# Reordering a software-pipelined attention and feed-forward kernel: two pairs of score banks, a ring of three, new orders on all engines, straight code

## Chip, cores and metric

The kernel runs on one core of a Trainium2 chip. The metric is the device time of one execution in microseconds (us); lower is better. TensorE is called PE below, VectorE DVE, ScalarE ACT, GpSimd POOL and SyncE SP.

## What is computed

For each of 32 batch rows of 256 tokens and 512 channels, `x` gets a gated cross attention and then a gated feed-forward part with quantised matmuls. Cut to what matters:

```
# attention: queries from x, keys and values from the context and x
xn = layernorm(ctx, gm, bm); ln = layernorm(layernorm(x), gl, bl)
q = ln @ Wq;  k, v = split(concat([xn, ln], tokens) @ Wkv)     # 8 heads of 64, 512 keys, 256 queries
attn = softmax(q @ k.T * 8)
x = x + tanh(g_xattn) * ((attn @ v) @ Wout)
# feed-forward: w1, w2 rounded to -1, 0, 1; activations rounded to 8 bits by row
h = quant(layernorm(x)) @ quant(w1).T                          # 2048 channels
h = silu(depthwise_conv3(h) + conv_b)
x = x + tanh(g_ffn) * (quant(h) @ quant(w2).T)
```

## The kernel before

Everything of the attention is held as a high and a low 16-bit part, so each product is three matmuls (`split`, lines 466 to 473). One batch row passes through these stages, each a function of one engine with the row `b` as its argument:

- layer norms: `ctx_moments` and `x_moments` (DVE), `ctx_deviation` and `x_deviation` (POOL), `ctx_norm` and `x_norm` (ACT), transposes `ctxT` and `xT` (PE), `kv_affine` and `kv_hi` (ACT), `kv_lo` (POOL);
- projections `k`, `q`, `v` (PE), each drained by ACT (high part) and then DVE (low part, `k_lo_`, `q_lo_`, `v_lo_`);
- eight units of scores `s` = 0 to 7, a unit being two heads by 128 queries: `sim` (PE), `scores_max` (DVE), `exp` and `sums_scale` (ACT), `sums_inverse` (DVE), `probs_hi` or `probs_split` (ACT), and the low part by `probs_lo` (DVE, units 0, 2, 3, 5, 7) or `probs_lo_pool` (POOL, units 1, 4, 6). SP transposes both parts by DMA. `pv` (PE) takes two units at a time, `out_hi` (ACT) and `out_lo` (DVE) drain it;
- `wo` (PE), `residual`, `x1_moments`, `first_scale`, `first_cast` (DVE), `x1_deviation` (POOL), `x1_norm` and `first_round` (ACT);
- eight parts `j` of the hidden channels: `f1` (PE), `product` (DVE), `middle_tap` (POOL), `taps` (DVE, four instructions), then `silu` (ACT) four times, `channel_max` twice and `second_scale` (DVE), `amax` and `second_scales` (PE), `scale_rows` (ACT), `hidden_scaled` (POOL) and `second_quant` (DVE) four times, `f2` (PE), `result` (DVE), `store` (SP).

Each engine has its own program and they meet at counting semaphores alone. What an engine does in one iteration `t`, and in which order, is written out by hand in its `iteration(t, par)`; a call with `t - 4` works on the row that entered four iterations ago. An engine never passes over a call that waits. `live(t, lag)` leaves out rows that don't exist. `iterations` (line 303) writes iterations 0 to 5 and 30 to 36 out straight and runs 6 to 29 as a loop of two iterations a pass, that is twelve passes.

PSUM has eight banks: one for `pv`, two for the one pair of score banks `sim_ps`, and a ring of five, `gen`, that all other matmul groups share. `USES` lists the 29 groups of a row's worth of work in PE's order, with the semaphore that tells that the group's bank has been read; group n waits until group n - 5 has been read (`bank_free`, line 290).

The weights are prepared in the first iterations: the projections are loaded in iteration 1's place on SP, split by ACT (`projections_hi`) and DVE (`projections_lo`); `w1` and `w2` are then loaded, their magnitudes summed by ACT, and rounded by eight POOL instructions (`add_magic`, `take_magic`, lines 1324 to 1338) that stand in one piece ahead of POOL's iteration 2. PE transposes them ahead of its iteration 3 while DVE copies 32 tiles (`weight_tiles`).

Of the kernel before, what the change touches and what calls it, by code (L numbers as in the profile page):

```python
# [29 lines left out]
P = 128  # L30
# [18 lines left out]
GEN = 5  # L49
SIMS = 1  # L50
LAST = B + 5
LOOP0, LOOP1 = 6, B - 2
WEIGHTS = 3


def build(nc, x, ctx_in, g_xattn, g_ffn, Wq, Wkv, Wout, gm, bm, gl, bl, w1, conv_w, conv_b, w2, out):
    with ExitStack() as stack:
# [195 lines left out]

        def silus(i):

            return z[:, 2 * i:2 * i + 2, :, :].rearrange("p j n c -> p j c n")
# [5 lines left out]
        def due(count):  # L262
# [6 lines left out]
            ("f1", 1, 4, sig.u_ready, FCH, 2), ("f1", 2, 4, sig.u_ready, FCH, 3), ("f1", 3, 4, sig.u_ready, FCH, 4),  # L269
            ("ctxT", 0, 1, sig.zT_ready, 8, 2), ("f1", 4, 4, sig.u_ready, FCH, 5), ("ctxT", 1, 1, sig.zT_ready, 8, 4),  # L270
            ("f1", 5, 4, sig.u_ready, FCH, 6), ("k", 3, 2, sig.k_lo, DT, 4), ("f1", 6, 4, sig.u_ready, FCH, 7),
            ("v", 2, 2, sig.v_lo, KT, 3), ("q", 1, 2, sig.q_lo, 2, 2), ("v", 3, 2, sig.v_lo, KT, 4),
            ("f2", 0, 5, sig.out_ready, TT, 1), ("xT", 0, 1, sig.zT_ready, 8, 6), ("xT", 1, 1, sig.zT_ready, 8, 8),
            ("f1", 7, 4, sig.u_ready, FCH, 8), ("f2", 1, 5, sig.out_ready, TT, 2), ("v", 0, 1, sig.v_lo, KT, 1),
            ("wo", 0, 3, sig.x1_ready, TT, 1), ("wo", 1, 3, sig.x1_ready, TT, 2), ("v", 1, 1, sig.v_lo, KT, 2),
            ("q", 0, 1, sig.q_lo, 2, 1), ("amax", 0, 4, sig.am2_ready, 1, 1), ("k", 0, 1, sig.k_lo, DT, 1),
            ("k", 1, 1, sig.k_lo, DT, 2), ("s2", 0, 4, sig.sc2_ready, 1, 1), ("d1", 0, 3, sig.dq1_ready, 1, 1),
            ("k", 2, 1, sig.k_lo, DT, 3), ("f1", 0, 3, sig.u_ready, FCH, 1), ("pad", 29, None, None, 0, 0),
# [63 lines left out]
        def _(sp):  # L342
# [79 lines left out]
            def iteration(t, par):  # L422
                if live(t, 3):
                    transpose_lo(t - 3, 5)
                    load_residual(t - 3)
                    transpose_hi(t - 3, 6)
                    transpose_lo(t - 3, 6)
                    transpose_hi(t - 3, 7)
                    transpose_lo(t - 3, 7)
                if live(t, 2):  # L430
                    transpose_hi(t - 2, 0)
                if live(t, 0):
                    load_ctx(t)
                if live(t, 2):
                    transpose_lo(t - 2, 0)
                if live(t, 5):
                    store(t - 5, 0, 1 - par)
                if live(t, 2):
                    transpose_hi(t - 2, 1)
                    transpose_lo(t - 2, 1)  # L440
                    transpose_hi(t - 2, 2)
                if live(t, 5):
# [3 lines left out]
                if live(t, 0):  # L446
                    load_x(t)
                if at(t, 0):
                    constants()
                if live(t, 2):  # L450
# [3 lines left out]
                if live(t, 3):  # L454
                    quant_transpose(t - 3)
                if live(t, 2):
                    transpose_lo(t - 2, 4)
                    transpose_hi(t - 2, 5)

            iterations(sp, iteration, weights)  # L460
# [4 lines left out]
        def _(pe):  # L465
# [9 lines left out]
            def mean(i):  # L475

                pe.wait_ge(sig.wabs_ready, 2 * i + 2)
                for part in range(2):
# [4 lines left out]
            def weights(t):  # L483
                if t == 0:
                    pe.wait_ge(sig.const_ready, 1)
                if t != WEIGHTS:
                    return

                n = 0
                for b in range(WEIGHTS):  # L490
                    for use, part, lag, reader, per_row, count in USES:
                        if lag is not None and b - lag >= 0:
                            pe.wait_ge(reader, per_row * (b - lag) + count)
# [67 lines left out]
            def k(b, j):  # L561
                if at(b, 0):
                    pe.wait_ge(sig.proj_lo, 2)
# [7 lines left out]
            def q(b, part):  # L571
                if at(b, 0):
                    pe.wait_ge(sig.proj_lo, 1)
# [9 lines left out]
            def v(b, j):  # L583
                if at(b, 0):
                    pe.wait_ge(sig.proj_lo, 2)
# [63 lines left out]
            def iteration(t, par):  # L649
                if live(t, 4):  # L650
                    f1(t - 4, 1)
                    f1(t - 4, 2)
                    f1(t - 4, 3)
                if live(t, 1):
                    ctxT(t - 1, 0)
                if live(t, 4):
                    f1(t - 4, 4)
                if live(t, 2):
                    sim(t - 2, 0)
                if live(t, 1):  # L660
                    ctxT(t - 1, 1)
                if live(t, 4):
                    f1(t - 4, 5)
                if live(t, 2):
                    k(t - 2, 3)
                if live(t, 3):
                    pv(t - 3, 2, 1 - par)
                if live(t, 4):
                    f1(t - 4, 6)
                if live(t, 2):  # L670
                    sim(t - 2, 1)
                if at(t, 2):
                    mean(0)
                if at(t, 2):
                    mean(1)
                if live(t, 2):
                    v(t - 2, 2)
                    q(t - 2, 1)
                    sim(t - 2, 2)
                    v(t - 2, 3)  # L680
                if live(t, 5):
# [771 lines left out]
```

## Time and profile before

| | |
|---|---|
| median of 3 runs | 2374.59 us (2370.26 to 2375.68) |
| the profiled execution, its time | 2366.4 us |
| its span, first to last instruction | 2364.6 us |
| granted TensorE clock, mean | 0.947 of full |
| busy: PE, DVE, ACT, POOL | 2053.6, 2124.4, 1664.7, 1262.9 us |

A row of the profile names source line, engine, operation and tiles. Times inside the profile are counted from the first instruction. Where an instruction is held up inside its engine, the hold shows as a longer duration and not as idle time, so the spread between the shortest, median and mean duration of one form is to be read beside the busy time. DVE instructions that follow each other overlap by some 0.08 us, so the distance between two starts is what one costs.

### The profile page before, as it was taken

Reading aid. Unit: us, or ns where it says so; the run is one execution under the profiler, and the core shown is the slowest. Engines: PE = TensorE matmul, PEld = TensorE weight load, DVE = VectorE, ACT = ScalarE, POOL = GpSimd, SP = SyncE. Lnnn points to the kernel's source line nnn. Section 1 sums busy time; section 2 is a strip of 40 time slices with the busy share of each in tenths; the row PEclk is TensorE's granted clock in tenths of the full one; section 3 lists DMA queues with packets and bytes.
Section 4 is the critical chain, followed back from the end, with each engine's and each line's share of the span. In section 5 each row is a group of like instructions: output and inputs, shape, how many; then the busy total and the mean of one; then the engine's idle time right before and its main releaser. Section 6 shows DMA issues by size and latency. Waiting matters only on the chain.

```text
span 2364.6 us, 46557 instructions
## 1 busy us (share of the span) xinstructions
PE 2053.6 (87%) x13896; PEld 1134.4 (48%) x13896; DVE 2124.4 (90%) x3595; ACT 1664.7 (70%) x3242; POOL 1262.9 (53%) x1264
## 2 busy tenths in 40 slices
PE   3599899999898999989899998989899899999755
PEld 1255454455454545455454545545454555554332
DVE  2278999999898999989899998989999899999987
ACT  4568777877677787777778677777877777777530
POOL 1624656455555544565555456555545655655455
PEclk9699999999999999999999999999999999999976
DMA  7145455544545554554555445455544545553330
GB/s 249 29 96 104 94 99 103 95 92 101 90 95 96 107 90 95 98 94 96 95 107 93 92 94 97 97 95 106 93 93 97 94 97 102 100 103 68 81 65 20
DMA packets 621773, 225.57 MB, mean 95 GB/s; under 512 B 584672, under 2 KB 584672, under 8 KB 621024
## 3 DMA queue, kind: packets, MB, share of 16 engines
q1 hardware_dynamic: 618928, 214.04, 47.3%
q10 hardware_dynamic: 2608, 8.39, 0.9%
q8 instruction: 147, 2.41, 0.4%
q14 instruction: 90, 0.74, 0.1%
HBM read 62.96 MB, written 16.78 MB: 34 GB/s over the span
## 4 chain that ended last, share of the span: by engine, by line
PE 44%; DVE 33%; issue 14%; POOL 3%; ACT 3%; DVEq 1%; DMA 1%; SPq 0%; POOLq 0%; ACTq 0%
PE gen L470 8%; PE gen L471 8%; PE gen L472 8%; DVE p_split L1077 7%; DVE late L1147 6%; PE gen L645 5%; PE gen L636 5%; DVE nmax L1062 4%; PE sim_ps L522 4%; DVE late L1141 3%; PE pv_ps L538 3%; DVE late L1132 3%; DVE late L1151 2%; DVE v_l L1089 1%; POOL late L1374 1%
## 5 line engine op out<-in xcount | busy, mean ns | idle before, releaser
L778 ACT ACTIVATE probs<-sim_ps,nmax 128x512 f32<-128x512 f32 x512 | 346.6, 682 | 189.0 <-DVE nmax L1062 183.2
L1357 POOL TENSOR_SCALAR late<-late,cw,cb 128x256 f32<-128x256 f32 x512 | 386.9, 766 | 131.7 <-DVE late L1141 98.8
L1380 POOL TENSOR_TENSOR kvT_l<-zT,kvT_h 128x512 f16<-128x512 f32 x128 | 171.3, 1339 | 471.2 <-ACT kvT_h L831 471.2
L790 ACT ACTIVATE p_split<-probs,rinv 128x512 f16<-128x512 f32 x320 | 213.8, 718 | 264.4 <-DVE rinv L1069 264.4
L1374 POOL TENSOR_TENSOR late<-late,sc 128x1024 f32<-128x1024 f32 x128 | 313.1, 2458 | 133.5 <-ACT sc L862 133.5
L636 PE MATMUL gen<-xqT,wT 128*128 128x256 bf16 x2048 | 283.1, 293 | 81.6 <-issue 72.7
L1062 DVE TENSOR_REDUCE nmax<-sim_ps 128x2 f32<-128x1024 f32 x256 | 310.6, 1213 | 46.9 <-PE sim_ps L522 45.8
L1077 DVE SCALAR_TENSOR_TENSOR p_split<-probs,rinv,p_split 128x512 f16<-128x512 f32 x320 | 327.3, 1063 | 1.1 <-ACT p_split L790 1.1
L645 PE MATMUL gen<-wT,late 128*128 128x512 bf16 x1024 | 253.1, 387 | 33.2 <-DVE late L1132 21.1
L636 PEld LDWEIGHTS gen<-xqT,wT 128*128 128x128 bf16 x2048 | 205.6, 105 | 153.6 <-issue 103.3
L1147 DVE SCALAR_TENSOR_TENSOR late<-late,cw 128x256 f32<-128x256 f32 x512 | 260.5, 548 | 0.0
L1141 DVE TENSOR_TENSOR late<-gen,dq 128x512 f32<-128x512 f32 x256 | 172.4, 680 | 76.6 <-PE gen L636 58.1
L470 PE MATMUL gen<-kvT_h,wkv_h 128*128 128x512 f16 x512 | 201.9, 394 | 42.6 <-DVE late L1141 42.6
L1151 DVE SCALAR_TENSOR_TENSOR late<-late,cw 128x256 f32<-128x256 f32 x512 | 237.0, 501 | 0.0
L470 PE MATMUL gen<-wkv_h,kvT_h 128*128 128x512 f16 x512 | 199.7, 390 | 36.8 <-POOL kvT_l L1380 22.8
L1387 POOL TENSOR_TENSOR p_split<-probs,p_split 128x1024 f16<-128x1024 f32 x96 | 204.3, 2128 | 6.8 <-ACT p_split L802 6.8
L471 PE MATMUL gen<-kvT_l,wkv_h 128*128 128x512 f16 x512 | 201.3, 393 | 0.0
L472 PE MATMUL gen<-kvT_h,wkv_l 128*128 128x512 f16 x512 | 200.8, 392 | 0.0
L472 PE MATMUL gen<-wkv_h,kvT_l 128*128 128x512 f16 x512 | 199.1, 389 | 0.0
L471 PE MATMUL gen<-wkv_l,kvT_h 128*128 128x512 f16 x512 | 199.0, 389 | 0.0
L538 PE MATMUL pv_ps<-pT,v_h 128*64 128x256 f16 x2048 | 195.0, 278 | 1.3 <-DVE oT_l L1083 1.3
L1132 DVE TENSOR_SCALAR late<-late 128x1024 bf16<-128x1024 f32 x128 | 174.5, 1365 | 10.5 <-POOL late L1374 10.5
(131 smaller groups left out, 4584.9 us busy)
## 6 DMA issues: line engine op xcount, KB each, us to landing
cin<-in_ctx SPq DMA_DIRECT2D x32, 512.0 KB, 3.7
xin<-in_x SPq DMA_DIRECT2D x32, 512.0 KB, 4.1
late<-in_x SPq DMA_DIRECT2D x32, 512.0 KB, 4.2
out<-late SPq DMA_DIRECT2D x64, 256.0 KB, 2.0
pT<-p_split SPq DMA_TRANSPOSE x512, 3.2
late<-in_L_ffn_w ACTq DMA_DIRECT2D x1, 4096.0 KB, 19.1
wT<-in_L_xattn_Wkv SPq DMA_DIRECT2D x1, 2048.0 KB, 12.0
late<-in_L_ffn_w ACTq DMA_DIRECT2D x1, 2048.0 KB, 8.3
```

What stands on the lines that cost most here:

```text
L470: nc.tensor.matmul(ps, lh, rh, start=(i == 0), stop=False)
L471: nc.tensor.matmul(ps, lh, rl, start=False, stop=False)
L472: mm = nc.tensor.matmul(ps, ll, rh, start=False, stop=(i == n - 1))
L636: mm = nc.tensor.matmul(bank("f1", j)[:, i * S:(i + 1) * S], w1T[:, d, c], xqT[:, d, :], start=(d == 0), stop=(d == DT - 1))
L645: mm = nc.tensor.matmul(bank("f2", j), hq[:, c // 2, j * P:(j + 1) * P, c % 2], w2T[:, c, :], start=(c == 0), stop=(c == CT - 1))
L778: nc.scalar.activation(probs[:, s % 2, h, :], sim_ps[:, s % SIMS, h, :], ACT.Exp, bias=nmax[:, s % 2, h:h + 1], scale=1.0, accum_out=psums ...
L1062: nc.vector.tensor_reduce(nmax[:, s % 2, :], sim_ps[:, s % SIMS, :, :], AX.X, ALU.max, negate=True).then_inc(sig.max_ready, 1)
L1077: lo = nc.vector.scalar_tensor_tensor(p_split[:, s % 2, 1, part], probs[:, s % 2, h, :], rinv[:, s % 2, h:h + 1], p_split[:, s % 2, 0, par ...
L1147: nc.vector.scalar_tensor_tensor(y[:, c, :], u[:, j % 4, c % 2, 0:S], cw[:, c, 0:1], y[:, c, :], ALU.mult, ALU.add) \
L1151: nc.vector.scalar_tensor_tensor(y[:, c, :], u[:, j % 4, c % 2, 2:S + 2], cw[:, c, 2:3], y[:, c, :], ALU.mult, ALU.add) \
L1357: nc.gpsimd.tensor_scalar(y[:, c, :], u[:, j % 4, c % 2, 1:S + 1], cw[:, c, 1:2], cb[:, c:c + 1], ALU.mult, ALU.add) \
L1374: nc.gpsimd.tensor_tensor(silus(i), silus(i), rows(), ALU.mult) \
```

## The change

- `GEN` 5 becomes 3 and `SIMS` 1 becomes 2: there are two pairs of score banks, and the ring has three banks, whose groups are listed in a new order. `sim` may now run one unit ahead of the `exp` that reads the other pair.
- The loop is gone: all 37 iterations are written out.
- The order of calls within an iteration is new on all five engines, and several calls move to another iteration (`f1` parts 1 to 6 and `product` parts 0 to 3 one earlier, `sim` 0 to 3 one earlier, `ctxT` one earlier, `f2` part 0 one earlier; POOL's `hidden_scaled`, `ctx_deviation`, `x_deviation`, `kv_lo` 2 and 3 and two `middle_tap` one iteration number later).
- The weight work is cut up. The eight rounding instructions move from POOL to DVE, singly between other calls of iterations 1 to 3. The loads start in iteration 0: `Wkv` first on SP, ahead of the context of row 0, and `w1`'s second half and `w2` first on ACT. The splitting goes projection by projection, the means one by one, and PE's weight transposes stand inside iteration 3, after `sim` 4 and 5.

No instruction of a row's work is added or taken away. The core of the diff:

```diff
-GEN = 5
-SIMS = 1
+GEN = 3
+SIMS = 2
 LAST = B + 5
-LOOP0, LOOP1 = 6, B - 2
...
         USES = [
...
+            ("v", 2, 2, sig.v_lo, KT, 3), ("xT", 0, 1, sig.zT_ready, 8, 6), ("q", 1, 2, sig.q_lo, 2, 2),
+            ("v", 3, 2, sig.v_lo, KT, 4), ("f1", 7, 4, sig.u_ready, FCH, 8), ("xT", 1, 1, sig.zT_ready, 8, 8),
+            ("f2", 1, 5, sig.out_ready, TT, 2), ("wo", 0, 3, sig.x1_ready, TT, 1), ("wo", 1, 3, sig.x1_ready, TT, 2),
+            ("v", 0, 1, sig.v_lo, KT, 1), ("k", 0, 1, sig.k_lo, DT, 1), ("k", 1, 1, sig.k_lo, DT, 2),
+            ("amax", 0, 4, sig.am2_ready, 1, 1), ("ctxT", 0, 0, sig.zT_ready, 8, 2), ("s2", 0, 4, sig.sc2_ready, 1, 1),
+            ("q", 0, 1, sig.q_lo, 2, 1), ("k", 2, 1, sig.k_lo, DT, 3), ("d1", 0, 3, sig.dq1_ready, 1, 1),
+            ("v", 1, 1, sig.v_lo, KT, 2), ("f1", 0, 3, sig.u_ready, FCH, 1), ("f1", 1, 3, sig.u_ready, FCH, 2),
+            ("f1", 2, 3, sig.u_ready, FCH, 3), ("f1", 3, 3, sig.u_ready, FCH, 4), ("ctxT", 1, 0, sig.zT_ready, 8, 4),
+            ("k", 3, 1, sig.k_lo, DT, 4), ("f1", 4, 3, sig.u_ready, FCH, 5), ("f2", 0, 4, sig.out_ready, TT, 1),
+            ("f1", 5, 3, sig.u_ready, FCH, 6), ("f1", 6, 3, sig.u_ready, FCH, 7), ("pad", 29, None, None, 0, 0),
         ]
...
-        def iterations(eng, iteration, weights=None):
+        def iterations(eng, iteration):
 
-            for t in range(0, LOOP0):
-                if weights:
-                    weights(t)
-                iteration(t, t % 2)
-            with eng.Fori(LOOP0, LOOP1, 2) as t:
-                iteration(t, 0)
-                iteration(t + 1, 1)
-            for t in range(LOOP1, LAST):
+            for t in range(LAST):
                 iteration(t, t % 2)
```

One iteration after the change on the three engines that matter most, in order; the number in brackets is the lag (`sim[2] 4` is `sim(t - 2, 4)`), and what is done once is marked with its iteration:

```
PE:   f2[5] 0,3; v[2] 2; xT[1] 0; q[2] 1; pv[3] 3; v[2] 3; f1[4] 7; sim[2] 4; sim[2] 5; (3: weight_transposes);
      xT[1] 1; f2[5] 1,0 1,1 1,2 1,3; wo[3] 0; pv[2] 0; wo[3] 1; v[1] 0; k[1] 0; k[1] 1; amax[4]; sim[2] 6; pv[2] 1;
      ctxT[0] 0; second_scales[4]; q[1] 0; (1: mean 0); k[1] 2; sim[2] 7; sim[1] 0; first_units[3]; v[1] 1;
      (1: mean 1); sim[1] 1; f1[3] 0, 1, 2; pv[2] 2; f1[3] 3; ctxT[0] 1; k[1] 3; f1[3] 4; f2[4] 0,0 0,1;
      sim[1] 2; sim[1] 3; f1[3] 5; f2[4] 0,2; f1[3] 6
DVE:  taps[4] 1; second_quant[5] 2, 3; sums_inverse[2] 0; k_lo_[2] 3; product[4] 4; taps[4] 2; product[4] 5;
      scores_max[2] 2; product[4] 6; out_lo[3] 2; sums_inverse[2] 1; result[5] 0; taps[4] 3; probs_lo[2] 0;
      scores_max[2] 3; v_lo_[2] 2; ctx_moments[0]; (1: projection_lo 2); q_lo_[2] 1; (2: add_magic 2); (3: take_magic 3);
      sums_inverse[2] 2; taps[4] 4; sums_inverse[2] 3; taps[4] 5; v_lo_[2] 3; product[4] 7; out_lo[3] 3;
      scores_max[2] 4; (3: weight_tiles); taps[4] 6, 7; result[5] 1; probs_lo[2] 2, 3; residual[3] 0; channel_max[4] 0;
      residual[3] 1; sums_inverse[2] 4; scores_max[2] 5; (2: add_magic 3); x1_moments[3]; channel_max[4] 1;
      v_lo_[1] 0; sums_inverse[2] 5; out_lo[2] 0; k_lo_[1] 0; (2: take_magic 1); second_scale[4]; k_lo_[1] 1;
      scores_max[2] 6; probs_lo[2] 5; first_scale[3]; x_moments[0]; (0: constants, projection_lo 0, 1); (1: mean_unit 0);
      sums_inverse[2] 6; q_lo_[1] 0; (1: add_magic 0); out_lo[2] 1; first_cast[3]; second_quant[4] 0;
      scores_max[2] 7; scores_max[1] 0; (1: take_magic 0); second_quant[4] 1; k_lo_[1] 2; sums_inverse[2] 7;
      v_lo_[1] 1; (1: mean_unit 1); scores_max[1] 1; (1: add_magic 1); product[3] 0, 1, 2; probs_lo[2] 7;
      (2: take_magic 2); product[3] 3; taps[3] 0
POOL: middle_tap[5] 6, 7; kv_lo[2] 2, 3; ctx_deviation[1]; x1_deviation[4]; probs_lo_pool[3] 4;
      hidden_scaled[5] 0, 1, 2, 3; probs_lo_pool[3] 6; middle_tap[4] 0, 1, 2; x_deviation[1]; middle_tap[4] 3;
      kv_lo[1] 0; middle_tap[4] 4, 5; probs_lo_pool[2] 1; kv_lo[1] 1
```

## Rows read from the trace of the kernel before

**Rows 1.** The page: busy us of the engines, and one queue's packets, MB, share

```profile
PE 2053.6 (87%) x13896; PEld 1134.4 (48%) x13896; DVE 2124.4 (90%) x3595; ACT 1664.7 (70%) x3242; POOL 1262.9 (53%) x1264
...
q8 instruction: 147, 2.41, 0.4%
```

**Rows 2.** Sums by stretch: two rows in the loop, one after it, the loop

```profile
core 0: us, PE busy (x) PEld busy (x) DVE busy (x) ACT busy (x) POOL busy (x), PEclk, DMA share, GB/s
...
1286.40:1357.50 71.10, 64.20 (x431) 35.88 (x430) 61.68 (x112) 51.60 (x104) 37.98 (x39) 0.93 0.52 94
1357.50:1425.70 68.20, 62.85 (x433) 34.55 (x432) 67.18 (x113) 51.24 (x102) 38.53 (x39) 0.97 0.49 97
...
2044.10:2112.20 68.10, 62.83 (x432) 34.55 (x431) 67.01 (x112) 51.23 (x102) 38.61 (x39) 0.97 0.48 97
458.30:1976.60 1518.30, 1383.34 (x9460) 766.14 (x9458) 1418.86 (x2444) 1131.94 (x2224) 842.78 (x858) 0.96 0.52 96
```

**Rows 3.** Timeline of DVE: an instruction of second_scale, once a row, rows 25 and 29

```profile
1976.58 0.42 DVE L1165 TENSOR_REDUCE am<-gen 128x2 f32<-128x256 f32 x1
...
2247.81 0.42 DVE L1165 TENSOR_REDUCE am<-gen 128x2 f32<-128x256 f32 x1
```

**Rows 4.** Waits between 460 and 2044 us: total, times, longest

```profile
PE gen L636 <- issue: 72.7, 22, 4.3
DVE late L1141 <- PE gen L636: 57.0, 18, 5.0
```

**Rows 5.** Groups of instructions: busy us, mean ns, idle before

```profile
L1077 DVE SCALAR_TENSOR_TENSOR p_split<-probs,rinv,p_split 128x512 f16<-128x512 f32 x320 | 327.3, 1063 | 1.1 <-ACT p_split L790 1.1
...
L1147 DVE SCALAR_TENSOR_TENSOR late<-late,cw 128x256 f32<-128x256 f32 x512 | 260.5, 548 | 0.0
...
L1151 DVE SCALAR_TENSOR_TENSOR late<-late,cw 128x256 f32<-128x256 f32 x512 | 237.0, 501 | 0.0
...
L1132 DVE TENSOR_SCALAR late<-late 128x1024 bf16<-128x1024 f32 x128 | 174.5, 1365 | 10.5 <-POOL late L1374 10.5
```

**Rows 6.** The same DVE lines: shortest/median/longest ns

```profile
L1077 DVE SCALAR_TENSOR_TENSOR p_split<-probs,rinv,p_split x320: 720/747/2896, 77.1 to 2268.0; 128x512 f16<-128x512 f32 x160
...
L1132 DVE TENSOR_SCALAR late<-late x128: 676/686/2892, 262.4 to 2353.7; 128x1024 bf16<-128x1024 f32 x128
...
L1147 DVE SCALAR_TENSOR_TENSOR late<-late,cw x512: 457/473/2705, 208.0 to 2333.1; 128x256 f32<-128x256 f32 x171
...
L1151 DVE SCALAR_TENSOR_TENSOR late<-late,cw x512: 468/473/1376, 209.8 to 2333.9; 128x256 f32<-128x256 f32 x171
```

**Rows 7.** Timeline from 1093 us: start, duration, instruction

```profile
1093.03 2.42 POOL L1374 TENSOR_TENSOR late<-late,sc 128x1024 f32<-128x1024 f32 x1
1093.11 2.89 DVE L1132 TENSOR_SCALAR late<-late 128x1024 bf16<-128x1024 f32 x1 [0.25 <-POOL late L1374]
```

**Rows 8.** Timeline of PE: two successive matmuls of 512 columns

```profile
1346.96 0.38 PE L470 MATMUL gen<-wkv_h,kvT_h 128*128 128x512 f16 x1
1347.17 0.38 PE L471 MATMUL gen<-wkv_l,kvT_h 128*128 128x512 f16 x1
```

**Rows 9.** The chain of work: start us, us, what

```profile
1003.38 1.43 PE pv_ps L538 x24
1007.54 0.75 PE sim_ps L522 x6
...
1032.47 0.85 PE gen L550 x4
```

**Rows 10.** Timeline of POOL: the first weight rounding, and what follows the eighth

```profile
78.82 3.68 POOL L1327 TENSOR_SCALAR late<-late,wscale 128x4096 f32<-128x4096 f32 x1 [18.69 <-DVE wscale L1012]
...
108.24 2.26 POOL L1380 TENSOR_TENSOR kvT_l<-zT,kvT_h 128x512 f16<-128x512 f32 x2
```

**Rows 11.** Timeline of DVE, the gap behind it

```profile
116.64 1.23 DVE L1062 TENSOR_REDUCE nmax<-sim_ps 128x2 f32<-128x1024 f32 x1 [23.82 <-PE sim_ps L522]
```

**Rows 12.** DMA issues: KB, us from issue to landing

```profile
wT<-in_L_xattn_Wkv SPq DMA_DIRECT2D x1, 2048.0 KB, 12.0
```

More of the change, by code:

```diff
@@ L481, in mean, with weight_transposes @@
                 mm.then_inc(sig.wsum_psum, 1)
[L483 to L487, printed above, removed]
+            def weight_transposes(t, used):
                 n = 0
[L490 to L493, printed above, removed]
+                for d in range(GEN):
+                    if free := slot_free(t, used + d):
+                        pe.wait_ge(*free)
                 pe.wait_ge(sig.w_rounded, 2)
@@ L1196, in iteration @@
-                if live(t, 4):
-                    product(t - 4, 3)
-                    taps(t - 4, 0)
+                    second_quant(t - 5, 3)
                 if live(t, 2):
-                    scores_max(t - 2, 0)
-                if live(t, 3):
-                    probs_lo(t - 3, 7)
+                    sums_inverse(t - 2, 0)
+                    k_lo_(t - 2, 3)
                 if live(t, 4):
                     product(t - 4, 4)
-                    taps(t - 4, 1)
+                    taps(t - 4, 2)
@@ L1206, in iteration @@
+                    product(t - 4, 5)
                 if live(t, 2):
-                    sums_inverse(t - 2, 0)
+                    scores_max(t - 2, 2)
                 if live(t, 4):
-                    taps(t - 4, 2)
+                    product(t - 4, 6)
+                if live(t, 3):
+                    out_lo(t - 3, 2)
                 if live(t, 2):
-                    scores_max(t - 2, 1)
+                    sums_inverse(t - 2, 1)
+                if live(t, 5):
+                    result(t - 5, 0, 1 - par)
@@ L1255, in iteration @@
                 if live(t, 2):
-                    scores_max(t - 2, 4)
                     probs_lo(t - 2, 2)
+                    probs_lo(t - 2, 3)
                 if live(t, 3):
@@ L1302, in iteration @@
                 if live(t, 2):
-                    sums_inverse(t - 2, 6)
+                    scores_max(t - 2, 7)
                 if live(t, 1):
-                    k_lo_(t - 1, 1)
+                    scores_max(t - 1, 0)
+                if at(t, 1):
+                    take_magic(0)
+                if live(t, 4):
+                    second_quant(t - 4, 1)
+                if live(t, 1):
                     k_lo_(t - 1, 2)
                 if live(t, 2):
-                    scores_max(t - 2, 7)
-                if at(t, 0):
-                    projections_lo()
+                    sums_inverse(t - 2, 7)
+                if live(t, 1):
+                    v_lo_(t - 1, 1, 1 - par)
+                if at(t, 1):
+                    mean_unit(1)
+                if live(t, 1):
+                    scores_max(t - 1, 1)
+                if at(t, 1):
+                    add_magic(1)
+                if live(t, 3):
+                    product(t - 3, 0)
+                    product(t - 3, 1)
+                    product(t - 3, 2)
+                if live(t, 2):
+                    probs_lo(t - 2, 7)
+                if at(t, 2):
+                    take_magic(2)
+                if live(t, 3):
+                    product(t - 3, 3)
+                    taps(t - 3, 0)
             iterations(dve, iteration)
@@ L1391, in iteration @@
                 if live(t, 5):
+                    middle_tap(t - 5, 6)
+                    middle_tap(t - 5, 7)
+                if live(t, 2):
+                    kv_lo(t - 2, 2)
+                    kv_lo(t - 2, 3)
+                if live(t, 1):
+                    ctx_deviation(t - 1)
+                if live(t, 4):
+                    x1_deviation(t - 4)
+                if live(t, 3):
+                    probs_lo_pool(t - 3, 4)
+                if live(t, 5):
+                    hidden_scaled(t - 5, 0)
+                    hidden_scaled(t - 5, 1)
                     hidden_scaled(t - 5, 2)
-                if live(t, 4):
-                    middle_tap(t - 4, 0)
+                    hidden_scaled(t - 5, 3)
                 if live(t, 3):
```

533 lines of the change are left out of this document (261 added, 272 removed).

## The prediction

> **What bounds the kernel now.** The page comes first: DVE is busy for 2124.4 us of the span and PE for 2053.6 us, POOL for hardly more than half [rows 1]. Averages over the whole span hide the fill and the drain, so the sums by stretch are next [rows 2]. In a row after the loop DVE is busy for 67.01 of 68.10 us: it is the bound there and has 1.1 us of idle time. In the loop, rows of two kinds alternate: one of 71.10 us with DVE busy for only 61.68 us, and one of 68.20 us with 67.18 us busy. A pass takes two iterations, so one of the two kinds holds the jump.
>
> Is DVE's busy time work? Four of its lines have a mean far above their median [rows 5, 6]. A timeline shows how: a `second_quant` that starts 0.08 us after a POOL `hidden_scaled` of 2.42 us takes 2.89 us where its median is 0.686 us [rows 6, 7]. It was held for 2.2 us, the rest of POOL's instruction. What is lost in this way is mean less median, times the count: `probs_lo` (1.063 - 0.747) x 320 = 101 us, `second_quant` (1.365 - 0.686) x 128 = 87 us, the two lines of `taps` (0.548 - 0.473) x 512 = 38 us and (0.501 - 0.473) x 512 = 14 us. That is 240 us, or 7.5 us a row. DVE's own work in a row is so 67.0 - 7.5 = 59.5 us.
>
> PE is the next bound. Matmuls of 512 columns start 0.216 us apart (0.21 in the two rows shown) [rows 8]; a row has 152 of them (`k` and `v` 96, `wo` 24, `f2` 32), 32.8 us, and 112 of half the size (`q` 48, `f1` 64), 12.1 us. Eight `sim` at 0.75 us, four `pv` at 1.43 us and four groups of transposes at 0.85 us add 15.1 us [rows 9], and three small groups about 1 us: 61 us. So no order brings a row under 61 us, and the sum below must stay above it.
>
> **The change, part by part.**
>
> The loop. From row 3 to row 25 there are 22 rows in 1518.3 us, 69.0 us each [rows 2]. From row 25 to row 29, in straight code, it is (2247.81 - 1976.58) / 4 = 67.8 us [rows 3]. PE's waits for nothing but its own sequencer come ahead of `f1`, 72.7 us in 22 pieces, and DVE's `product` waits for that `f1` for 57.0 us in 18 [rows 4]: this is the jump, as `f1` part 1 is PE's first call of an iteration. The term is 22 x (69.0 - 67.8) = 27 us. Its bounds are 0, if loading a straight program stalls as much, and 57 us, if all of DVE's wait comes back. I take 27, since POOL catches up in the pause and DVE is held less in such a row (61.68 us busy), so that most of the 57 is given back already. Loading speaks for little: the rows 25 to 29 are straight code, and the queue of instructions moves 2.41 MB for 46557 of them, 52 bytes each, so that the loop too reloads its body each pass [rows 1].
>
> The port orders. At stake are 7.5 us a row over some 29 full rows. In the new order DVE has, while POOL runs its four `hidden_scaled` in a row (4 x 2.42 = 9.7 us), mostly work on one SBUF operand: `scores_max` three times, `first_scale`, `x_moments`, drains of PSUM, `product`. POOL has its `middle_tap` and `kv_lo` beside DVE's `taps` still. POOL's slack is large: 38.6 of 68.1 us busy [rows 2], so it may be held without loss. But it is not clean: `probs_lo` 5, `first_cast` and `second_quant` 0 and 1 stand in the stretch of `hidden_scaled`. Bounds: nothing saved (0), and all of it (7.5 x 29 = 218 us, cut by PE's 61 us to 67.8 - 61 = 6.8 us a row, 197 us). I take half, 3.7 us a row, 107 us.
>
> By the Trainium skill (SBUF — State Buffer, Who interferes with whom) a DVE instruction with two SBUF inputs, or one in a two-port mode, and a GpSimd instruction exclude each other for a whole instruction, and the order of issue decides who waits. The trace agrees with its hold of 2.2 us [rows 7]. The same rule would make the unbroken stretch of `hidden_scaled` a place where nothing gets in between; that is the second rival below, which is priced from rows.
>
> Banks. Two pairs of scores let `sim` go ahead of `exp`. That is worth nothing by itself, as DVE and not the scores' chain is the bound. The ring's price is the loss of two banks: each of 29 groups a row waits for the group three before it, not five. In the new order `f1` 0, 1, 2 stand together, and `f1` 3, 4, 5 wait for `product` of DVE with `probs_lo` 7, `taps` and `second_quant` between them; `q` 1 waits for `result` 0. Behind such a wait PE holds `sim` and `pv`, and for `sim` waits the chain of DVE and ACT. With PE at 61 us and the row near 64 there are 3 us for all waits. Bounds: 0, and one wait of 1.2 us, about two DVE instructions (two `second_quant` at 0.69 us [rows 6]), at each of eight `f1`, 9.6 us a row. I take 0.7 us a row, 20 us, nearer the low end because `k`, `v` and `wo`, 152 - 32 = 120 matmuls in groups of twelve (2.6 us), stand between most `f1` and give DVE time.
>
> The fill. Now PE and DVE wait for POOL's eight roundings: they run from 78.82 to 108.24 us, 29.4 us, and only then comes `kv_lo` [rows 10]. DVE's `scores_max` waits 23.8 us of it [rows 11]. That goes. In its place DVE gets eight instructions of 4096 elements: at `second_quant`'s rate (1024 elements, 0.686 us [rows 6]) 4 x 0.686 x 8 = 22 us, at POOL's duration (3.68 us [rows 10]) 29 us, spread over iterations 1 to 3, where DVE is partly idle. An instruction of 2.7 us delays whatever stands behind it on DVE, `scores_max` and the drains, and PE after them. The context of row 0 stands behind `Wkv`, which takes 12.0 us to land [rows 12], with 6 MB of ACT's loads beside it; but `k` needs `Wkv` before anything else. Bounds: 35 us gained (the whole of 29.4 and an earlier start), 10 us lost. I take 20 gained: the 23.8 us less some of the 22 added that doesn't hide. SP's queue gets `Wq` and `Wout` behind `load_x`, in an iteration with no transposes: nothing. The 32 weight copies, with three banks and not five, stay bound by DVE: nothing. The drain: nothing, 10 us either way.
>
> The sum, against the profiled execution's own 2366.4 us (its span is 2364.6 us): 2366.4 - 27 - 107 + 20 - 20 = 2232 us. A row is then 67.8 - 3.7 + 0.7 = 64.8 us, above PE's 61. That execution is 8 us, 0.35%, below the median of the runs; I give 2236 us, between the sum and the sum shifted by those 8.
>
> **Rivals.**
>
> 1. The port waits nearly vanish (1.5 us a row remain), and the ring costs 0.3 us. For it: POOL is busy for 38.6 us, and DVE's four exposed lines cost about 320 x 0.66 + 128 x 0.60 + 1024 x 0.39 = 690 us, 21.6 us a row, at start distances 0.08 us under their medians. Together 60 us, which fits into 62 only without a gap. Time: 2366.4 - 27 - 6.0 x 29 + 9 - 20 = 2154 us. Chance 0.17.
>
> 2. The waits move and do not shrink. DVE's exposed instructions in the stretch of `hidden_scaled` (two halves of `probs_lo` 5, `first_cast`, two `second_quant`) each lose on average half of 2.42 us: 5 x 1.2 = 6 us, and `taps` 6 and 7 with `probs_lo` 2 and 3 beside `kv_lo` lose the remaining 1.5. For it: just such pairs lose now [rows 7], and both engines wait on semaphores set by ACT, so small shifts bring them together again. Time: 2366.4 - 27 + 20 - 20 = 2339 us. Chance 0.22.
>
> 3. Slower: the ring of three. PE waits at `f1` for `product` eight times a row for 1.2 us, 9.6 us. A row is then 61 + 9.6 = 70.6 us, 2.8 above now, and the time 2366.4 - 27 - 20 + 2.8 x 29 = 2401 us. It decides from 67.8 + 47 / 29 = 69.4 us a row, that is from 8.4 us of PE waits. Against it: DVE has a product ready 0.68 us after `f1` if it stands next in its order. Chance 0.13.
>
> 4. It does nothing: straight code stalls where the jump did, and the new orders are bound by DVE as the old. 2366 us. Chance 0.04.
>
> **How the numbers follow.** The forecast itself has 0.44. Its own range is 2190 to 2290: from 5 to 2 us saved a row. Cases 1 and 2 are faster too, so faster is 0.44 + 0.17 + 0.22 = 0.83; case 4 is 0.04, with 0.2% as what a measurement of this kernel can tell; slower is 0.13. The range is 2145 to 2355: it leaves out case 3, case 4 and the low tail of case 1.
>
> **What would show it.** The sums by stretch of a middle row: 64 to 65 us, DVE busy over 95% of it, no alternation. Mean less median of the four DVE lines: 120 us in all and not 240. No wait of PE for its sequencer ahead of `f1` longer than 1 us. PE's waits for `product`, the drains and `result`, ahead of its ring groups: under 4 us a row. No wait of DVE for `sim` over 10 us in the fill. The prediction is wrong if these four lines still lose 7 us a row, if PE is busy and waiting on DVE for more than 4 us a row, or if the fill is no shorter.

## The result, and the profile after

The changed kernel took 2356.31 us, the median of four runs (2351.26 to 2360.72), against 2375.14 us before on the same chip: a ratio of 0.9921, with a 95% interval of 0.9894 to 0.9948. It is faster by 0.8%, where 2236 us and a range of 2145 to 2355 us were forecast. The profiled execution has a span of 2349.5 us. Stretches of a trace are compared below with stretches of a trace, and times of whole kernels are medians.

The page of the changed kernel, busy time by engine:

```profile
PE 2030.2 (86%) x13896; PEld 1144.5 (49%) x13896; DVE 2212.2 (94%) x3603; ACT 1640.3 (70%) x3242; POOL 1197.3 (51%) x1256
```

DVE is busy for 88 us more than before [rows 1]. The eight rounding instructions, which are now its own, are 4 x 2.345 + 4 x 2.283 = 18.5 us of that, by these lines, whose fourth instruction each, on the tile `wT`, takes as long:

```profile
L1046 DVE TENSOR_SCALAR late<-late,wscale x3: 2344/2345/2346, 64.7 to 94.9; 128x4096 f32<-128x4096 f32 x3
```

```profile
L1050 DVE TENSOR_SCALAR late<-late x3: 2283/2283/2287, 68.1 to 126.8; 128x4096 f32<-128x4096 f32 x3
```

The other 69 us came without any work being added to a row. The sums by stretch of the changed kernel: two rows in the middle, and rows 3 to 25, the same rows as the loop's stretch before:

```profile
1124.30:1194.80 70.50, 62.69 (x432) 35.48 (x430) 67.76 (x112) 50.56 (x102) 36.98 (x40) 0.95 0.48 94
1194.80:1263.30 68.50, 62.02 (x432) 35.03 (x434) 67.54 (x112) 50.64 (x102) 37.21 (x40) 0.98 0.51 97
...
430.90:1956.30 1525.40, 1372.82 (x9462) 775.14 (x9462) 1487.06 (x2444) 1113.93 (x2223) 816.51 (x859) 0.97 0.49 96
```

A row takes 1525.4 / 22 = 69.3 us against 69.0 [rows 2]. DVE is idle for 1.7 us of it and not 4.5: (1518.3 - 1418.9) / 22 before. So the jump's idle time is gone, and DVE is busy in its place: 1487.1 us of these 22 rows against 1418.9 before. With what, the mean durations of the changed kernel's groups tell (busy us, mean ns, idle before):

```profile
L1105 DVE SCALAR_TENSOR_TENSOR p_split<-probs,rinv,p_split 128x512 f16<-128x512 f32 x320 | 282.0, 932 | 0.1
L1179 DVE SCALAR_TENSOR_TENSOR late<-late,cw 128x256 f32<-128x256 f32 x512 | 253.5, 536 | 0.0
L1175 DVE SCALAR_TENSOR_TENSOR late<-late,cw 128x256 f32<-128x256 f32 x512 | 226.1, 483 | 0.8 <-POOL late L1390 0.8
...
L1160 DVE TENSOR_SCALAR late<-late 128x1024 bf16<-128x1024 f32 x128 | 153.0, 1218 | 3.6 <-POOL late L1407 3.6
...
L1154 DVE CAST xq<-xq 128x1024 bf16<-128x1024 int16 x32 | 72.6, 2269 | 0.0
...
L1150 DVE TENSOR_SCALAR d<-un,wmean 128x2 f32<-128x2 f32 x32 | 69.8, 2180 | 0.0
...
L1145 DVE TENSOR_SCALAR un<-am 128x2 f32<-128x2 f32 x32 | 37.5, 1171 | 1.1
```

The first four lines are those of [rows 5]. Their medians are 0.748, 0.479, 0.477 and 0.683 us, so they are held for 59 + 29 + 3 + 68 = 159 us, where it was 240. The last three were no cost before: `first_cast` and the two instructions `un1` and `d1` of `first_scale`, which work on two numbers a partition. Their shortest and median durations in the changed kernel:

```profile
L1145 DVE TENSOR_SCALAR un<-am x32: 169/1128/2373, 170.9 to 2286.1; 128x2 f32<-128x2 f32 x32
```

```profile
L1150 DVE TENSOR_SCALAR d<-un,wmean x32: 211/2245/2248, 171.2 to 2288.6; 128x2 f32<-128x2 f32 x32
```

```profile
L1154 DVE CAST xq<-xq x32: 414/2506/2517, 173.8 to 2290.7; 128x1024 bf16<-128x1024 int16 x32
```

Unheld they take 0.17, 0.21 and 0.41 us. They are held for (1.171 - 0.169 + 2.180 - 0.211 + 2.269 - 0.414) x 32 = 154 us, 4.8 us a row. Here a median is no longer the unheld duration, as nearly every one of the 32 is held; the shortest has to be read. The timeline of the changed kernel shows the place, first POOL, then DVE:

```profile
1198.28 9.88 POOL L1407 TENSOR_TENSOR late<-late,sc 128x1024 f32<-128x1024 f32 x4 [3.34 <-ACT sc L869]
```

```profile
1198.75 1.22 DVE L1143 TENSOR_REDUCE am<-late 128x2 f32<-128x1024 f32 x1
1199.99 1.13 DVE L1145 TENSOR_SCALAR un<-am 128x2 f32<-128x2 f32 x1
1201.16 0.17 DVE L1147 RECIPROCAL s<-un 128x2 f32<-128x2 f32 x1
1201.24 2.25 DVE L1150 TENSOR_SCALAR d<-un,wmean 128x2 f32<-128x2 f32 x1
...
1205.95 2.50 DVE L1154 CAST xq<-xq 128x1024 bf16<-128x1024 int16 x1
1208.37 2.61 DVE L1160 TENSOR_SCALAR late<-late 128x1024 bf16<-128x1024 f32 x1
```

Here "held" means that an instruction has started but lasts longer than its shortest duration. POOL's four `hidden_scaled` follow each other without a gap. The reduction and the reciprocal pass beside them; `un1` waits for the end of the first, `d1` for the second, the cast for the fourth, and `second_quant` 0 for the `probs_lo_pool` behind it. In the old order `first_scale` stood ahead of `second_scale`, and so was over before `hidden_scaled` could start.

PE waits for DVE ahead of ring groups in two places of the changed kernel, (31.7 + 9.3) / 23 = 1.8 us a row, between 460 and 2044 us:

```profile
PE gen L471 <- DVE v_l L1117: 31.7, 23, 1.5
```

```profile
PE gen L643 <- DVE v_l L1117: 9.3, 23, 0.7
```

### The profile page after: what moved, and what is told of

It is laid out like the page before. It is cut to its first block and busy times, and to the rows that moved or that the text cites. A ratio compares the mean times of both kernels' runs of the same rounds, so it can differ in the third digit from the quotient of the medians.

```text
span 2349.5 us, 42544 instructions
## 1 busy us (share of the span) xinstructions
PE 2030.2 (86%) x13896; PEld 1144.5 (49%) x13896; DVE 2212.2 (94%) x3603; ACT 1640.3 (70%) x3242; POOL 1197.3 (51%) x1256
## 3 DMA queue, kind: packets, MB, share of 16 engines
q8 instruction: 114, 1.87, 0.3%
## 5 line engine op out<-in xcount | busy, mean ns | idle before, releaser
L1390 POOL TENSOR_SCALAR late<-late,cw,cb 128x256 f32<-128x256 f32 x512 | 333.6, 661 | 471.0 <-issue 209.9
L1413 POOL TENSOR_TENSOR kvT_l<-zT,kvT_h 128x512 f16<-128x512 f32 x128 | 192.2, 1511 | 248.8 <-ACT kvT_h L838 248.8
L1105 DVE SCALAR_TENSOR_TENSOR p_split<-probs,rinv,p_split 128x512 f16<-128x512 f32 x320 | 282.0, 932 | 0.1
L1420 POOL TENSOR_TENSOR p_split<-probs,p_split 128x1024 f16<-128x1024 f32 x96 | 216.4, 2254 | 123.9 <-ACT p_split L809 123.9
L804 ACT ACTIVATE probs<-probs,rinv 128x512 f32<-128x512 f32 x192 | 128.1, 714 | 194.1 <-DVE rinv L1097 194.0
L643 PE MATMUL gen<-wT,late 128*128 128x512 bf16 x1024 | 245.4, 383 | 18.7 <-DVE v_l L1117 10.8
L1179 DVE SCALAR_TENSOR_TENSOR late<-late,cw 128x256 f32<-128x256 f32 x512 | 253.5, 536 | 0.0
L520 PE MATMUL sim_ps<-k_h,q_h 64*128 64x512 f16 x512 | 103.7, 399 | 148.6 <-ACT probs L785 86.4
L1175 DVE SCALAR_TENSOR_TENSOR late<-late,cw 128x256 f32<-128x256 f32 x512 | 226.1, 483 | 0.8 <-POOL late L1390 0.8
L827 ACT ACTIVATE zT<-gen,affine 128x256 f32<-128x256 f32 x256 | 130.6, 567 | 133.1 <-PE gen L548 132.6
L471 PE MATMUL gen<-kvT_h,wkv_h 128*128 128x512 f16 x512 | 194.1, 379 | 2.5 <-POOL kvT_l L1413 1.7
```

Source lines behind the costliest of these rows:

```text
L471: nc.tensor.matmul(ps, lh, rh, start=(i == 0), stop=False)
L643: mm = nc.tensor.matmul(bank("f2", j), hq[:, c // 2, j * P:(j + 1) * P, c % 2], w2T[:, c, :], start=(c == 0), stop=(c == CT - 1))
L1105: lo = nc.vector.scalar_tensor_tensor(p_split[:, s % 2, 1, part], probs[:, s % 2, h, :], rinv[:, s % 2, h:h + 1], p_split[:, s % 2, 0, par ...
L1175: nc.vector.scalar_tensor_tensor(y[:, c, :], u[:, j % 4, c % 2, 0:S], cw[:, c, 0:1], y[:, c, :], ALU.mult, ALU.add) \
L1179: nc.vector.scalar_tensor_tensor(y[:, c, :], u[:, j % 4, c % 2, 2:S + 2], cw[:, c, 2:3], y[:, c, :], ALU.mult, ALU.add) \
L1390: nc.gpsimd.tensor_scalar(y[:, c, :], u[:, j % 4, c % 2, 1:S + 1], cw[:, c, 1:2], cb[:, c:c + 1], ALU.mult, ALU.add) \
```

## The experiments

All were timed beside the kernel before, in three groups; its median was 2371.1, 2371.6 and 2371.9 us in them and 2375.1 us in the measurement of the changed kernel. So a difference between medians of two groups is good to some 4 us only. Where a row's length is given it is that of rows 3 to 25, as above. A row's DVE time is split in three: idle time (the stretch less DVE's busy time), holds (mean less unheld duration by line), and the rest, which is its own work.

**The old orders in straight code.**

```diff
-            for t in range(0, LOOP0):
+            for t in range(LAST):
                 if weights:
                     weights(t)
                 iteration(t, t % 2)
-            with eng.Fori(LOOP0, LOOP1, 2) as t:
...
```

> The kernel before with its loop written out and nothing else changed. Theory A (the jump is worth what the straight rows at the end of before showed): rows 3 to 25 fall from 69.0 to 67.8 us, time about 27 us below before; DVE's idle time falls from 4.5 to about 1 us a row and its holds rise from 6.9 to about 9 us. Theory B (straight code pays elsewhere, as the rows of 70.5 us in the changed kernel suggest): rows alternate less regularly but their mean stays at 69, time within 5 us of before.

It took 2345.87 us, a ratio of 0.9896 (0.9879 to 0.9912). Rows 3 to 25, and the means of `probs_lo` and `second_quant`, in this kernel:

```profile
458.80:1956.20 1497.40, 1367.40 (x9418) 757.05 (x9461) 1474.00 (x2444) 1128.37 (x2224) 847.49 (x858) 0.98 0.49 98
```

```profile
L1072 DVE SCALAR_TENSOR_TENSOR p_split<-probs,rinv,p_split 128x512 f16<-128x512 f32 x320 | 354.4, 1147 | 1.3 <-ACT p_split L785 1.1 <-issue 0.2
...
L1127 DVE TENSOR_SCALAR late<-late 128x1024 bf16<-128x1024 f32 x128 | 217.5, 1701 | 12.7 <-POOL late L1369 12.7
```

A row is 68.1 us with 1.06 us idle: theory A, 25 us of the 27. This simplest part alone is faster than the whole change. The holds are the news. With 0.683 us as the unheld duration of `second_quant`, since its own median of 2.19 us in this kernel is that of a held one, they are (1.147 - 0.747) x 320 + (1.701 - 0.683) x 128 = 258 us on two lines, with 44 us of `taps` (means 0.539 and 0.493 us in this kernel) 302 us, 9.4 us a row. In the rows 3 to 25 DVE's idle time fell by 3.5 us a row and the row by only 0.95 us: some 2.5 us came back as holds. That POOL got ahead in the loop's pauses, and DVE met it less, fits this but was not tested by itself. DVE's own work is so 68.1 - 1.1 - 9.4 = 57.6 us.

**The new orders in the loop.** The changed kernel with iterations 6 to 29 as a loop of two again.

> The changed kernel with the loop over iterations 6 to 29 put back. Theory A (in the new orders DVE has 1.7 us of idle time a row, so a jump of some 5 us on one engine costs up to 3 us a pass): 12 passes, 20 to 35 us above the changed kernel. Theory B (the jump is absorbed, since the two pairs of score banks and the phase shift between the engines' iterations give cover): within 5 us of the changed kernel.

2411.57 us, 55 us above the changed kernel and 1.0186 (1.0136 to 1.0236) of before. Its four runs spread from 2400 to 2425 us, so the 55 us are good to some 10 us. Its rows 3 to 25:

```profile
430.20:2013.80 1583.60, 1390.58 (x9418) 780.91 (x9464) 1495.04 (x2444) 1118.83 (x2223) 801.83 (x859) 0.95 0.48 93
```

A row is 72.0 us, with 4.0 us idle. Theory A in kind, but twice as dear as thought: 2.65 us a row, 5.3 us a pass in these rows, and 55 / 12 = 4.6 us a pass over the whole. In the new orders the loop would have made the change a loss.

**The two tiny instructions, by column.**

```diff
-                nc.vector.tensor_scalar(d1[:, :], un1[:, :], wmean[:, 0:1], None, ALU.mult).then_inc(sig.d1_ready, 1)
+                for tt in range(TT):
+                    d = nc.vector.tensor_scalar(d1[:, tt:tt + 1], un1[:, tt:tt + 1], wmean[:, 0:1], None, ALU.mult)
+                d.then_inc(sig.d1_ready, 1)
```

and `un1` in the same way.

> The changed kernel with the two tiny instructions of first_scale (un1, d1, 128x2) issued as two instructions of one element a partition each. Theory A (they are held by hidden_scaled because an instruction of two elements from SBUF takes both ports, one of one element can't): they last 0.17 to 0.21 us each, 3 us a row come free; less two more instructions of 0.1 us and what other DVE instructions lose in their place, 40 to 85 us below the changed kernel. Theory B (any DVE instruction that reads SBUF is held, or the row is bound by PE): the holds stay at 1.1 and 2.2 us, no gain over 5 us.

2228.26 us, 0.9398 (0.9381 to 0.9415) of before and 128 us below the changed kernel. The instructions in this kernel, `un1`, `d1` and the cast:

```profile
L1146 DVE TENSOR_SCALAR un<-am x64: 142/149/154, 170.9 to 2163.9; 128x1 f32<-128x1 f32 x64
```

```profile
L1153 DVE TENSOR_SCALAR d<-un,wmean x64: 193/199/206, 171.2 to 2164.3; 128x1 f32<-128x1 f32 x64
```

```profile
L1158 DVE CAST xq<-xq x32: 418/633/2668, 174.0 to 2165.6; 128x1024 bf16<-128x1024 int16 x32
```

With one element each, not one of 128 instructions is held. The cast is held less too: its mean falls from 2.27 to 0.84 us, 46 us in all, which theory A didn't count, and that is why the gain is larger than its 40 to 85 us. DVE now reaches the cast late in POOL's second `hidden_scaled` and not in its fourth, as a row from the middle shows, POOL and then DVE:

```profile
1133.53 10.52 POOL L1411 TENSOR_TENSOR late<-late,sc 128x1024 f32<-128x1024 f32 x4 [3.34 <-ACT sc L869]
```

```profile
1135.24 0.21 DVE L1146 TENSOR_SCALAR un<-am 128x1 f32<-128x1 f32 x2
...
1138.36 0.63 DVE L1158 CAST xq<-xq 128x1024 bf16<-128x1024 int16 x1
1138.91 2.89 DVE L1164 TENSOR_SCALAR late<-late 128x1024 bf16<-128x1024 f32 x1
```

A row is 65.3 us. By the Trainium skill (VectorE: DVE Perf Modes, Mode 2×_2P) an instruction such as `tensor_scalar`, with a single tensor input and with source and destination in SBUF, reads the tensor through both ports if its outermost dimension that isn't one is even, or odd and equal in source and destination; one number a partition has no such dimension. The trace agrees: two elements are held for up to 2.2 us and one is never.

**d1 alone.** The same with `un1` left as it was.

> The changed kernel with d1 alone by column, un1 as it was. Theory A (each is held for what is left of the POOL instruction that runs: 2.0 us for d1, 1.0 us for un1): 50 to 85 us below the changed kernel, un1 still at 1.1 us. Theory B (once one goes, the next two-port instruction meets the same POOL instruction, so the hold only passes on): under 20 us, with the cast or second_quant held longer.

2315.93 us, 0.9755 (0.9734 to 0.9776), 40 us below the changed kernel. The lines of `un1` and the cast in this kernel:

```profile
L1145 DVE TENSOR_SCALAR un<-am x32: 169/1126/2372, 171.6 to 2251.1; 128x2 f32<-128x2 f32 x32
```

```profile
L1156 DVE CAST xq<-xq x32: 417/2080/2094, 174.7 to 2255.1; 128x1024 bf16<-128x1024 int16 x32
```

Between the theories. `d1`'s 2.0 us a row are free, but the cast is still held for 1.7 us, and DVE's idle time rises to (1501.4 - 1446.3) / 22 = 2.5 us. Freeing `un1` as well brings 88 us more, though it is held for 32 us in all: the cast's mean falls with it from 1.93 to 0.84 us, another 35 us, and DVE's idle time from 2.5 to 1.8 us a row, another 23 us. Holds don't add up: each shifts what meets POOL next.

**The columns in the old orders.** Both by column, on the old kernel in straight code.

> The kernel before in straight code, with un1 and d1 issued by column too. Theory A (the columns are worth 128 us only because the new order puts first_scale beside hidden_scaled; in the old one the tiny instructions lasted 0.17 and 0.21 us): within 5 us of the straight kernel before, 2346 us, perhaps 6 us above for two more instructions a row. Theory B (tiny two-port instructions cost the other engine something wherever they stand): at least 20 us below it.

2341.04 us, 0.9857 (0.9835 to 0.9880), 5 us below the straight kernel, with the same 68.1 us a row. Theory A: in the old orders the two tiny instructions cost nothing that their form could cure.

**hidden_scaled on an eighth.** The other tokens' hidden values stay unscaled.

```diff
-                nc.gpsimd.tensor_tensor(silus(i), silus(i), rows(), ALU.mult) \
+                nc.gpsimd.tensor_tensor(silus(i)[:, :, :, 0:32], silus(i)[:, :, :, 0:32], rows()[:, :, :, 0:32], ALU.mult) \
```

> The changed kernel with hidden_scaled on 32 of 256 tokens only (the other tokens of the hidden layer stay unscaled): POOL's instruction falls from 2.4 to about 0.4 us, all else is as it was. Theory A (the row is bound by DVE and its holds, of which hidden_scaled makes about 7 of 10 us a row): a row falls from 69.3 to 62 to 64 us, 170 to 210 us below the changed kernel. Theory B (PE with its ring of three is just behind at 68 us): a row stays above 67 us, less than 50 us below, and DVE's idle time rises by what the holds give back.

2137.35 us, 0.9015 (0.9000 to 0.9030), 219 us below the changed kernel. Rows 3 to 25:

```profile
411.10:1784.20 1373.10, 1317.96 (x9418) 759.73 (x9460) 1350.55 (x2443) 1111.90 (x2223) 647.73 (x859) 1.00 0.54 106
```

`d1` in its old form and the cast, in this kernel:

```profile
L1150 DVE TENSOR_SCALAR d<-un,wmean x32: 207/208/300, 171.0 to 2082.4; 128x2 f32<-128x2 f32 x32
```

```profile
L1154 DVE CAST xq<-xq x32: 416/418/428, 173.7 to 2083.9; 128x1024 bf16<-128x1024 int16 x32
```

Neither is held once POOL's instruction is short (0.46 us), with their form and place as they were. A row of 62.4 us with three banks in the ring: PE keeps up. Only POOL's 7.7 us of work a row went, and PE and ACT did all theirs. Theory A, a little beyond its bounds.

**The cast on ACT,** in two kernels: with `un1` and `d1` by column, and alone.

```diff
+                act.wait_ge(sig.xi_ready, TT * (b + 1))
+                nc.scalar.activation(xq[:, :, :], xi, ACT.Copy).then_inc(sig.xq_ready, 1)
...
-                    first_cast(t - 3)
```

> The kernel with un1 and d1 by column, and first_cast moved to ACT behind first_round. Theory A (DVE is the bound): 0.35 us of work and 0.4 us of hold a row leave it, 15 to 25 us below 2228. Theory B (ACT's order is tight there; one more instruction of about 1 us ahead of probs_split 6 and exp 7 holds up the scores' chain and DVE waits): 0 to 30 us above 2228.

> The changed kernel with first_cast on ACT, and un1 and d1 as they were. Theory A (each hold is a price of its own): the 2.0 us of the cast and its 0.35 us of work come free, un1 and d1 stay held, 50 to 75 us below the changed kernel's 2356. Theory B (a row falls only when the instructions ahead of the cast are free as well, since POOL's next hidden_scaled catches whatever comes): under 25 us.

With the columns: 2163.28 us, 0.9113 (0.9093 to 0.9132), the best kernel of the study, 65 us below the columns alone and far beyond the 15 to 25 of theory A. Alone: 2268.18 us, 0.9576 (0.9555 to 0.9598), 88 us below the changed kernel, above theory A's 50 to 75, with `un1` and `d1` held as before. Rows 3 to 25, and the same stretch of the timeline as above, in the kernel with both cures:

```profile
412.90:1798.50 1385.60, 1318.77 (x9418) 760.47 (x9460) 1341.68 (x2466) 1131.01 (x2245) 837.07 (x859) 1.00 0.54 105
```

```profile
1173.84 0.21 DVE L1148 TENSOR_SCALAR un<-am 128x1 f32<-128x1 f32 x2
1174.09 0.17 DVE L1151 RECIPROCAL s<-un 128x2 f32<-128x2 f32 x1
1174.17 0.32 DVE L1155 TENSOR_SCALAR d<-un,wmean 128x1 f32<-128x1 f32 x2
...
1176.96 0.90 DVE L1166 TENSOR_SCALAR late<-late 128x1024 bf16<-128x1024 f32 x1
```

From `un1` to `second_quant` 0 DVE now needs 3.1 us and not 8.4. Why the cast's 0.8 us a row are worth 65 us can be read from `second_quant`, in the kernel with the columns alone and in the one with both:

```profile
L1164 DVE TENSOR_SCALAR late<-late 128x1024 bf16<-128x1024 f32 x128 | 162.7, 1294 | 3.6 <-POOL late L1411 3.6
```

```profile
L1166 DVE TENSOR_SCALAR late<-late 128x1024 bf16<-128x1024 f32 x128 | 105.7, 847 | 5.8 <-POOL late L1411 5.8
```

With the cast gone, `second_quant` 0 starts 3.1 us behind `un1` and not 3.7: it then meets the end of POOL's second instruction and is held for 0.2 us, where it met the start of the third and was held for 2.2 us. That is 57 us less on this line, beside the cast's own 27 us, and theory A didn't count it. A row is 63.0 us, PE and DVE are both busy for 60 to 61 us of it, and the granted clock is 1.00.

**The same two cures in the old orders.** Straight code, columns and cast on ACT, but the old orders and banks.

> The old orders and banks in straight code, with un1 and d1 by column and first_cast on ACT: all that made the new orders fast, without them. Theory A (in the old orders the cast wasn't held, so only its 0.35 us of work a row leave DVE, and holds of 9.6 us a row stay): 2325 to 2341 us, so that the new orders with three banks are worth some 165 us once the three small instructions are cured. Theory B (the cast on ACT is worth as much in the old orders): below 2300 us.

2369.78 us, 0.9995 (0.9984 to 1.0006), 29 us above the columns alone: neither theory. Rows 3 to 25, and DVE's longest wait between 460 and 1950 us:

```profile
461.90:1977.70 1515.80, 1372.15 (x9418) 756.07 (x9461) 1465.67 (x2466) 1149.39 (x2245) 853.37 (x858) 0.98 0.49 96
```

```profile
DVE k_l L1086 <- ACT k_h L832: 29.6, 22, 1.4
```

A row is 68.9 us; DVE is busy for 0.5 us less and idle for 1.3 us more than with the columns alone. The cast stands on ACT right ahead of the drain of `k` 0, for whose low part DVE now waits 1.3 us a row; in the kernel with the columns alone it doesn't wait for that drain. The new orders and banks, with the cures, are so 2370 - 2163 = 207 us better than the old with the same, or 178 us better than the best kernel in old orders. Some 30 us of either are the shorter fill (row 0's `second_scale` at 224.6 and at 254 to 255 us).

**d1 placed later.** In the changed kernel, in its old form, `d1` is a call of its own behind `second_quant` 1.

> The changed kernel with d1 in its old form of two elements, but placed behind second_quant 1, when hidden_scaled is over or nearly so. Theory A (place and form are two cures for one hold): d1 lasts 0.21 us and the time is near the 2316 us of d1 by column, 2295 to 2335. Theory B (PE's first_units then comes late and product 0 waits for its dq1): within 10 us of the changed kernel, with DVE's idle time up.

2433.49 us, 1.0269 (1.0247 to 1.0290): 77 us above the changed kernel. `d1` and a wait of this kernel between 430 and 1950 us:

```profile
L1152 DVE TENSOR_SCALAR d<-un,wmean x32: 214/217/2079, 177.5 to 2377.1; 128x2 f32<-128x2 f32 x32
```

```profile
PE gen L612 <- DVE d L1152: 156.5, 21, 7.5
```

The hold is cured (median 0.217 us), but PE stands at `first_units` for 7.5 us a row, with `v` 1, `sim` 1 and all `f1` queued behind it, and DVE's idle time rises to (1580.5 - 1450.1) / 22 = 5.9 us, most of it for the high part of `v` 1, which comes late from PE by way of ACT. Theory B in kind, but its bound was 10 us.

**The rounding back on POOL.** The eight calls leave DVE and stand in one piece in POOL's iteration 2.

> The changed kernel with the eight rounding instructions of the weights back on POOL in one piece in its iteration 2, behind kv_lo 2, 3 and ctx_deviation 1. Theory A (the piecewise placing on DVE makes the shorter fill: row 0's second_scale at 223.5 us against 254.6): 15 to 30 us above the changed kernel. Theory B (the fill is shorter because row work starts an iteration earlier, and the rounding is hidden either way): within 8 us.

2374.68 us, 1.0009 (0.9998 to 1.0020), 18 us above the changed kernel. The first instruction of `second_scale` that reads `amax`, row 0, in the kernel before, in the changed kernel and in this one:

```profile
254.61 0.42 DVE L1165 TENSOR_REDUCE am<-gen 128x2 f32<-128x256 f32 x1
```

```profile
223.48 0.42 DVE L1193 TENSOR_REDUCE am<-gen 128x2 f32<-128x256 f32 x1
```

```profile
242.77 0.41 DVE L1184 TENSOR_REDUCE am<-gen 128x2 f32<-128x256 f32 x1
```

Theory A: 19 us in the fill. Of the 31 us by which row 0 is ahead of its 254.6 us before, 12 are left for the new orders and the earlier loads; these two weren't separated.

Not tried: the new orders with five banks in the ring, for which PSUM's eight leave a single pair of score banks. By the order of calls this would lock up, with `sim` 5 directly behind `sim` 4 and `sim` 0 of the next row ahead of work that its release needs; no run shows it. So the three banks have no price of their own here, only the bound that the row of 62.4 us sets.

## Why the prediction was wrong

- **The bound.** Right: DVE, by its busy time including holds, in both kernels. Its own work was put at 59.5 us and is 57.6, since 7.5 us of holds a row was the mean over loop and straight rows, and straight rows, from which the busy time was taken, have 9.4.
- **The loop.** 27 us were forecast and 25 measured in the old orders, with the idle time and the returning holds as the prediction described them. That it is worth 55 us in the new ones wasn't foreseen. Straight code didn't stall for its loading: in the old orders its rows up to row 25 take 67.9 to 68.4 us each. The prediction's 2.41 MB of instructions left out a second queue of 0.74 MB; without the loop the two move 1.87 + 0.84 = 2.71 MB and not 3.15, so its conclusion stands.
- **The port orders.** This is the step that failed, with its term of 107 us. On the four lines that it named, the forecast half of 240 us came nearly true: 302 us in straight old code against 159 us, a gain of 143 us. But three instructions that the sum held at nothing took 154 us. The prediction put `first_scale` as a whole among the "work on one SBUF operand" that passes beside `hidden_scaled`. That holds for its reduction of 1.2 us, not for the two instructions of 0.2 us behind; the prediction had itself named two-port instructions as a second kind that is held, and didn't sort `first_scale` by it. `first_cast` it saw and didn't price in its likeliest case. Holds in straight code went so from 9.4 to 9.8 us a row, and nothing was left of the term. That the cause is these instructions beside `hidden_scaled` is shown from both sides: cured by column and with the cast on ACT the same orders take 2163 us, and left as they are beside a short `hidden_scaled` 2137 us. Of the 193 us that the first saves, about 154 us are their holds, and most of the rest is `second_quant` behind them (its mean is 1.218 us in the changed kernel and 0.847 us there).
- **The ring.** 0.7 us a row were forecast, and DVE's idle time is 0.7 us above that of the old straight code (1.7 and 1.06). The part of the banks in it is open. PE's waits for DVE ahead of ring groups are short in the changed kernel, 1.8 us a row, and none of them is for a `product`. That three banks allow a row of 62.4 us is shown, and with it that rival 3 is false.
- **The fill.** 20 us were forecast for all of it, and row 0 comes 31 us earlier: 19 us by the rounding, the other 12 by the new orders and the earlier loads. The roundings take 18.5 us on DVE, where 22 to 29 were estimated.
- **The sum by rows.** Against the old orders in straight code, row 0 is 31 us earlier, and the rows up to the last take 36 us more: 69.3 against 68.1 us each. The two nearly cancel: the changed kernel is 5 us longer by the spans of the two profiled executions and 10 us by the medians. So the 19 us against before are less than what the loop alone gives. In the rows of 70.5 us the granted clock is 0.95 and not 0.98; what lowers it wasn't tested.
- **The rivals.** Rival 2, that the waits move and do not shrink, came true, priced at 2339 us and with a chance of 0.22. It counted two halves of `probs_lo`, the cast and two `second_quant`, and missed the two instructions that cost most for their size. The range ended at 2355 us, since no case in it had holds that grow.
- **Its own signs of being wrong.** None of the three came. The four lines lose 159 / 32 = 5.0 us a row and not 7, PE waits for DVE less than 4 us a row, and the fill is shorter. What gave the miss away was the row of 69.3 us, and not 64 to 65: the signs watched four lines by name, and the cost went to three others.

## What to carry to other kernels

What an instruction costs beside a long one of the other engine isn't set by its own size: here one of two elements waited as long as one of a thousand (2.0 and 1.9 us), so list every small instruction of a stretch before it is moved beside long ones of the other engine. Read the shortest duration of a form next to its median, as a form that is always held hides in its median. When a forecast is to be tested, sum the holds over all lines and not over those that were suspected. Try the parts of a large reordering alone: here a written-out loop gave more than the whole, and issuing two tiny instructions by column was worth 128 us, where the whole had brought 19.

## What the runs showed of the hardware

- `tensor_scalar` on 128x2 numbers in SBUF was held for up to 2.2 us by a GpSimd instruction, and on 128x1 never (0.14 to 0.21 us, 128 of them). A reciprocal of 128x2 and a reduction of 128x1024 weren't held at the same place (0.17 and 1.2 us).
- The cast from int16 to bf16, 128x1024, takes 0.41 to 0.43 us unheld and was held to 2.7 us.
- Removing mean holds of 2.0 us, 1.0 us and 0.4 us a row (`d1`, `un1`, then the cast with its 0.4 us of work) brought 40, 88 and 65 us in this sequence, since others shrank or grew with them. The cast alone, with 1.9 us of hold and 0.4 us of work, brought 88 us.
- A loop over all engines cost 2.1 us a pass with the old orders and 4.6 us with the new: 25 and 55 us in all, for twelve passes. What sets the difference wasn't tested.
